# Where the biases of the self attention's queries and keys are added: by a product on TensorE, or in ScalarE's copies

### Which function is being tuned?

```python
x = x + xattn(layernorm(x), ctx_512, Wq, Wkv_expand, Wout)      # keys, values from the context
q = xn @ Wq + bq; k = xn @ Wk + bk; v = xn @ Wv + bv             # xn = layernorm(x)
scores = einsum('bdsh,bdth->bdst', q, k) / 4                     # 16 heads of 64
x = x + (softmax(scores) @ v) @ Wo + bo
x = x + gelu(f16(layernorm(x)) @ W0.T + bias0) @ W1.T + bias1    # 1024 -> 4096 -> 1024
```

### Which lines change?

The two bias rows of the queries and the keys leave the array of bias rows, and the four products that opened their accumulators with them are gone. The two vectors come in turned, as one array of 128 x 2 x 8, by a load of its own. The four copies of the transposes in the self attention are made as four activations of 128x128 each, with the function Identity and the bias as a value for each partition. The values' bias and the others stay as they were.

```diff
--- before.py
+++ after.py
@@ -82,9 +82,7 @@
 B1_ROW = B0_ROW + FFN // HIDDEN
 BO_ROW = B1_ROW + 1
 BV_ROW = BO_ROW + 1
-BQ_ROW = BV_ROW + 1
-BK_ROW = BQ_ROW + 1
-BIAS_ROWS = BK_ROW + 1
+BIAS_ROWS = BV_ROW + 1
 
 
 ACCS = 3
@@ -122,7 +120,7 @@
     return SPLIT_TILES.index(t)
 
 
-def build(nc, x, ctxT, weights, biases, out):
+def build(nc, x, ctxT, weights, biases, turned_biases, out):
     with ExitStack() as stack:
         def sb(name, shape, dt=F32):
             return stack.enter_context(nc.sbuf_tensor(name, shape, dt))
@@ -166,6 +164,7 @@
         bias_raw = v
         bias_parts = sb("bias_parts", [P, HIDDEN], F32R)
         pick = sb("pick", [P, BIAS_ROWS, P], F32R)
+        bias_T = sb("bias_T", [P, 2, KB])
         minus_odd = sb("minus_odd", [P, 1])
         stats = sb("stats", [P, HALVES, 6])
         mv = sb("mv", [P, 2])
@@ -191,6 +190,7 @@
         landed = [sem(f"landed{s}") for s in range(RAW)]
         piece_landed = {(t, n): sem(f"piece_landed{t}_{n}") for t in range(TILES) if pieces(t) > 1 for n in range(pieces(t))}
         hi_done, ready = sem("hi_done"), sem("ready")
+        bias_T_landed = sem("bias_T_landed")
         used = sem("used")
         first_half = sem("first_half")
         acc_taken = [sem(f"acc_taken{n}") for n in range(ACCS)]
@@ -243,6 +243,7 @@
                 load(t)
             sp.wait_ge(raw_cleared, 1)
             sp.dma_start(bias_raw[0:2 * BIAS_ROWS], biases).then_inc(bias_landed, 16)
+            sp.dma_start(bias_T[:], turned_biases).then_inc(bias_T_landed, 16)
             for t in range(C_V, TILES):
                 load(t)
             for n, cols in enumerate(OUT_PARTS):
@@ -339,6 +340,14 @@
 
                 act.wait_ge(t_full, use + 1)
                 nc.scalar.activation(dst[:].rearrange("p k t -> p (k t)"), bank_t[use % 2][:], ACT.Copy).then_inc(t_taken[use % 2], 1)
+
+            def take_biased_T(dst, which, h, use):
+
+                act.wait_ge(t_full, use + 1)
+                for k in range(PAIRS):
+                    last = nc.scalar.activation(dst[:, k], bank_t[use % 2][:, k * P:(k + 1) * P], ACT.Identity,
+                                                bias=bias_T[:, which, h * PAIRS + k:h * PAIRS + k + 1])
+                last.then_inc(t_taken[use % 2], 1)
 
             def exp(n):
 
@@ -397,20 +406,21 @@
             round_to(self_tile(0, 1) + 1)
             take_flat(self_tile(0, 0) + 1, self_acc(0, 0), self_t(0, 0))
             round_to(self_tile(1, 1))
-            take_T(qT, self_t(0, 0))
+            act.wait_ge(bias_T_landed, 16)
+            take_biased_T(qT, 0, 0, self_t(0, 0))
             round_to(self_tile(1, 1) + 1)
             take_flat(self_tile(1, 0) + 1, self_acc(1, 0), self_t(1, 0))
             round_to(self_tile(2, 0))
-            take_T(kT[:, half_blocks(0)], self_t(1, 0))
+            take_biased_T(kT[:, half_blocks(0)], 1, 0, self_t(1, 0))
             round_to(self_tile(2, 0) + 1)
             take_flat(self_tile(0, 1) + 1, self_acc(0, 1), self_t(0, 1))
             round_to(self_tile(2, 1))
-            take_T(qT, self_t(0, 1))
+            take_biased_T(qT, 0, 1, self_t(0, 1))
             exp(2)
             round_to(self_tile(2, 1) + 1)
             take_flat(self_tile(1, 1) + 1, self_acc(1, 1), self_t(1, 1))
             round_to(S_O)
-            take_T(kT[:, half_blocks(1)], self_t(1, 1))
+            take_biased_T(kT[:, half_blocks(1)], 1, 1, self_t(1, 1))
             take_spread(2, 0)
             round_to(S_O + 1)
             take_values(self_tile(2, 0) + 1, self_acc(2, 0), 0)
@@ -845,7 +855,7 @@
             pe.wait_ge(bias_ready, 1)
 
             def self_part(which, h, part, normed=None):
-                row = (BQ_ROW, BK_ROW, BV_ROW)[which], h
+                row = (BV_ROW, h) if which == 2 else None
                 half_tile(self_tile(which, h) + part, self_acc(which, h), part, normed, row)
 
             def self_T(which, h):
@@ -948,13 +958,14 @@
     ])
 
     biases = np.concatenate([np.asarray(b).reshape(-1, HIDDEN) for b in (
-        L0_ffn_bias0, L0_ffn_bias1, L0_attn_bo, L0_attn_bv, L0_attn_bq, L0_attn_bk)]).repeat(2, axis=0)
+        L0_ffn_bias0, L0_ffn_bias1, L0_attn_bo, L0_attn_bv)]).repeat(2, axis=0)
+    turned = np.stack([np.asarray(b).reshape(KB, P).T for b in (L0_attn_bq, L0_attn_bk)], axis=1)
 
     tokens = np.asarray(x).reshape(CORES, P, HIDDEN)
 
     context = np.asarray(ctx_512)[:, :SEQ, :].reshape(CORES, P, CKB, P).transpose(0, 3, 2, 1)
     ins = [{"in_x": np.ascontiguousarray(tokens[c]), "in_ctxT": np.ascontiguousarray(context[c]),
-            "in_weights": weights, "in_biases": biases} for c in range(CORES)]
+            "in_weights": weights, "in_biases": biases, "in_turned": np.ascontiguousarray(turned)} for c in range(CORES)]
 
     nc = bacc.Bacc("TRN2", target_bir_lowering=False, num_devices=1, dynamic_dma_scratch_size=1024)
     args = [nc.dram_tensor(n, a.shape, F32, kind="ExternalInput").ap() for n, a in ins[0].items()]
```

### What did one profiled run look like?

One profiled execution on the slowest core, in us unless ns is written; L12 is line 12 of the kernel. 1 busy time (PEld: TensorE's weight loads), 2 busy tenths in 40 slices (PEclk: granted clock), 3 DMA queues, 4 the chain that ended last, 5 costly groups with the idle time before them and its releaser, 6 DMA issues.

```text
span 197.2 us, 2444 instructions; the slowest of 8 cores (195.5 to 197.2 us)
## 1 busy us (share of the span) xinstructions
PE 174.9 (89%) x964; PEld 135.4 (69%) x964; DVE 160.6 (81%) x127; ACT 136.9 (69%) x124; POOL 8.9 (4%) x19
## 2 busy tenths in 40 slices
PE   0297997979999999999999999999999999866792
PEld 0244884768887888787778887777677778543571
DVE  0526795889798999779997778999989998868794
ACT  2056929364994678688655767898989997565962
POOL 3470000000001000000000001000000000000000
PEclk9999999999999999999999999999999999999998
DMA  5899999999999999999999999799999999999943
GB/s 153 279 319 322 341 347 332 367 324 332 366 337 346 342 346 347 346 339 296 324 334 319 342 354 334 256 291 296 332 331 349 346 324 342 327 352 330 283 167 106
DMA packets 10117, 62.22 MB, mean 316 GB/s; under 512 B 1129, under 2 KB 1513, under 8 KB 3067
## 3 DMA queue, kind: packets, MB, share of 16 engines
q1 hardware_dynamic: 10107, 62.08, 94.2%
HBM read 61.55 MB, written 0.52 MB: 315 GB/s over the span
## 4 chain that ended last, share of the span: by engine, by line
issue 32%; PE 27%; DMA 24%; DVE 9%; ACT 4%; SPq 2%; POOLq 0%; POOL 0%; DVEq 0%
DMA raw<-in_weights 24%; PE acc L668 17%; DVE w_lo L484 7%; PE bank_s L668 4%; ACT w_hi L316 2%; SPq L238 2%; PE bank_av L775 2%; PE bank_av L687 1%; PE bank_t L759 1%; DVE stats L499 1%; DVE res L497 1%; PE acc L678 1%; ACT spread_T L353 1%; DVE halfs L507 1%; PE bank_t L897 0%
## 5 line engine op out<-in xcount | busy, mean ns | idle before, releaser
L484 DVE TENSOR_TENSOR w_lo<-raw,w_hi 128x2048 fp32r<-128x2048 f32 (+2 forms) x62 | 124.7, 2046 | 15.3 <-ACT w_hi L316 15.3
L316 ACT ACTIVATE w_hi<-raw 128x2048 fp32r<-128x2048 f32 (+2 forms) x62 | 106.2, 1725 | 21.4 <-DMA raw<-in_weights 14.5
L668 PE MATMUL acc<-w_hi,xT_hi 128*128 128x512 f32 x124 | 50.0, 403 | 1.4 <-DVE w_lo L484 1.4
L668 PE MATMUL acc<-w_lo,xT_hi 128*128 128x512 f32 x124 | 48.5, 391 | 0.0
L668 PE MATMUL acc<-w_hi,acts 128*128 128x512 f32 x128 | 38.1, 394 | 0.9 <-ACT acts L358 0.9
L668 PE MATMUL bank_s<-w_hi,acts 128*128 128x512 f32 x64 | 25.8, 403 | 5.4 <-DVE w_lo L484 5.4
L668 PEld LDWEIGHTS acc<-w_hi,xT_hi 128*128 128x128 f32 x124 | 23.3, 188 | 7.7 <-issue 2.6
L668 PEld LDWEIGHTS acc<-w_hi,acts 128*128 128x128 f32 x128 | 23.9, 188 | 6.6 <-issue 1.4
L668 PEld LDWEIGHTS acc<-w_lo,xT_hi 128*128 128x128 f32 x124 | 23.3, 188 | 4.4
L668 PE MATMUL bank_s<-w_lo,acts 128*128 128x512 f32 x64 | 25.0, 391 | 0.0
L668 PEld LDWEIGHTS bank_s<-w_hi,acts 128*128 128x128 f32 x64 | 12.0, 187 | 10.7 <-issue 4.8
(11 more groups left out here) (69 smaller groups left out, 135.2 us busy)
## 6 DMA issues: line engine op xcount, KB each, us to landing
raw<-in_weights SPq DMA_DIRECT2D x55, 1024.0 KB, 15.7
raw<-in_weights SPq DMA_DIRECT2D x8, 256.0 KB, 20.7
raw<-in_weights SPq DMA_DIRECT2D x2, 512.0 KB, 23.9
res<-in_x SPq DMA_DIRECT2D x1, 512.0 KB, 4.7
out<-res SPq DMA_DIRECT2D x1, 256.0 KB, 2.1
out<-res SPq DMA_DIRECT2D x2, 128.0 KB, 1.9
ctx_T<-in_ctxT SPq DMA_DIRECT2D x1, 128.0 KB, 5.5
v<-in_biases SPq DMA_DIRECT2D x1, 72.0 KB
```

What stands on the lines that cost most here:

```text
L316: nc.scalar.activation(w_hi[:, slot, part], raw[:, t % RAW, part], ACT.Copy).then_inc(hi_done, 1)
L484: nc.vector.tensor_tensor(w_lo[:, slot, part], raw[:, t % RAW, part], w_hi[:, slot, part].bitcast(F32), ALU.subtract).then_inc(ready, 1)
L668: last = nc.tensor.matmul(bank, tokens, w, start=start and n == 0, stop=stop and n == len(passes) - 1)
```

### How fast was the old version?

| what | value |
|---|---|
| time, median of 3 runs | 198.9 us (198.55 to 199.74) |
| the profiled execution's own time | 198.89 us |
| its span on the slowest core | 197.2 us |
| spans of all cores | 195.5 to 197.2 us |
| TensorE (PE) busy | 174.9 us, 89% of the span |
| VectorE (DVE) busy | 160.6 us, 81% |
| ScalarE (ACT) busy | 136.9 us, 69% |
| DMA queue of the loads and stores | 94.2% of 16 engines' span, 62.08 MB |
| chain that ended last | issue 32%, PE 27%, DMA 24%, DVE 9%, ACT 4% |

### What happened to the run time?

New time over old: 1.0072, so slower.

The kernel after the change takes 200.59 us (median of 20 runs) against 199.07 us (20 runs) before. The ratio is 1.0072, with a 95% interval of 1.0052 to 1.0093: slower by about 1.4 us. In a few of these runs, and in nearly every run of the experiments, which ran on other chips, some cores were granted a clock near 0.86 instead of 1.00, so the ratio leaves such runs out, and the experiments are compared core by core: the mean span of the cores granted 0.97 or more ("full-clock cores") against that of the kernel before on the same chip, with the standard error taken over runs. The time is that of the slowest of eight cores. As a mean, the full-clock cores of the kernel after took 197.0 us over its 20 runs, against 196.2 us for the eight cores of the one profiled execution before: 0.8 us for a core.

What follows compares the result with a forecast made beforehand. The weight stream was taken to bound the kernel from about 30 us, with TensorE pacing it weakly. A gain of 1.2 us less 0.4 us for the load left 0.8 us: 198.1 us, range 197.0 to 199.3 us.

Steps and rivals of the forecast that it cites:

- The new transfer joins the full queue early and costs 0.1 to 0.4 us: In the early load queue: the new transfer of 128 short rows was estimated to cost 0.1 to 0.4 us.
- The removal saves 1.65 us of TensorE: In the self attention: removing four of eight bias products, 3.3 us together, should end the stage about 1.65 us earlier.
- The longer copies lie off the path, except where TensorE waits for the keys before the transposes of the probabilities: ScalarE's copies, 0.5 us longer per transpose, 2 us in all, fall in slack; only the keys' 0.3 us wait may grow 0.5.
- The end moves by what fills the dip of the DMA engines at 124 us: Between 124 and 128 us the DMA share falls to 0.70; the kernel's end gains at most the lost 1.2 us.
- The way to the other side: Strongest contrary case: short rows and longer copies cost more than the one recovered dip, giving 199.4 us.

### Why was the prediction wrong?

Forecast were 198.1 us, a gain of 0.8 us, with a range up to 199.3 us; the kernel took 200.59 us. The main cause is the new load of 128 rows of 64 bytes. Put alone into the kernel before, it made the cores that ran at the full clock 0.9 us slower on one chip and 1.0 us on another (standard errors 0.2); four of them made it 5.4 us. The saving on TensorE that should have stood against it was cancelled by the longer copies.

**The new transfer joins the full queue early and costs 0.1 to 0.4 us.** This is the step that failed: the term was sized from no row of the trace, and the load cost 0.9 to 1.0 us. Its 8 KB would be a fortieth of a microsecond at the stream's rate, but they are 128 rows of 64 bytes. Each transfer leaves sixteen completion marks, and the kernel waits for the last. The middle mark of the next tile of weights hardly moved even with four such loads (21.47 against 21.43 us), while the last one fell behind: it came 4.1 us after the middle with four loads, 1.5 to 1.65 us with one, 0.8 to 1.3 us with none. The weights that ScalarE awaits near 30 us came 1.0 us later on the slowest core and 0.5 us later in the mean of the eight. Nothing made up for it: from there to the second layernorm it is 27.0 us on fourteen of the sixteen cores of the two profiled executions (27.4 and 27.5 us on two), and from that to the third 60.0 us on all.

**The removal saves 1.65 us of TensorE.** Over-sized. It was read from busy times, and those of successive products overlap: products of 0.39 us start every 0.23 us. A bias product in the steady stream costs 0.23 to 0.34 us, and the first of the four stood in a wait: without it TensorE waits 0.43 us for the copy of the normed tokens. The whole gain was 0.55 us in the stage, as the kernel before without the four products shows: 59.4 to 59.5 us between the layernorms instead of 60.0, and a core faster by 0.5 us (standard error 0.25; 0.3 us on another chip).

**The longer copies lie off the path, except where TensorE waits for the keys before the transposes of the probabilities.** The copy's length was estimated well (1.1 us, measured 1.14), and the exception was the very place. It was named, with the right size of 0.5 us, and then left out of the sum. There the copy's extra 0.54 us undid the 0.54 us of lead: the wait grew from 0.25 to 0.80 us, and the stretch stayed at 60.02 us.

**The end moves by what fills the dip of the DMA engines at 124 us.** The dip was no reserve. On the slowest core it deepened from a share of 0.70 to 0.39. It goes with a late third layernorm: over the sixteen cores of the two profiled executions, the share between 120 and 132 us is 0.92 to 1.00 where this layernorm starts before 116.6 us and 0.75 to 0.76 where it starts at 117.8 us. And it doesn't set the end, which came 79.6 us behind the layernorm both on the core with a share of 1.00 and on the one with 0.75.

**The way to the other side** was named: short rows and longer copies cost more than the dip gives. Its size of 199.4 us, just outside the stated range, was too small, since the load cost more than twice the 0.4 us set for it.

What stays open: the load's 0.9 to 1.0 us for a core is less than the 1.4 us of the ratio, whose interval reaches down to 1.0 us. The ratio is that of the slowest of eight cores, though; the mean core of the kernel after was 0.8 us slower, against one execution before. The change without its load was 0.7 us slower than before at the full clock, with a standard error of 0.34 us, and equal on the cores granted a clock near 0.86 (0.1 us faster, standard error 0.2). So taking the load away did not clearly give the time back. Issuing the load nine tiles later cured the wait near 30 us but left the full-clock cores 1.0 us above those of before. The last completion marks fall behind from that later place on, by 0.7 to 1.1 us, which fits a load that costs the same in another place; whether something else of the change costs a little at the full clock isn't settled. It also isn't known which of the sixteen engines lag, nor why.

### What carries over to other kernels?

A small load in a stream that keeps the DMA engines full is not priced by its bytes, nor by the mean of the engines, but by the last of them: 8 KB in 128 short rows cost a core 1 us. Four such loads cost 5.4 us, and the same bytes in 16 rows of 512 bytes each 1.6 us, so few long rows are the layout to try first. Moving it to a later place in the stream did not help; keeping it out of the stream was not tried. The mean DMA share and GB/s don't show the cost; the wait for the next large tile does. A product in a steady stream is worth the distance between two starts, and a gain ends at the next wait for another engine, so lengthening what that engine does just there can cancel it, as 0.54 us did here with a gain of 0.54 us.

### What was not expected of the hardware?

Four loads of 8 KB in rows of 64 bytes delayed the weights by 3.1 us and the full-clock cores by 5.4 us, while the mean DMA share of the stretch fell only to 0.90. Two of the sixteen completion marks of the next tile account for the delay: they came 2.7 and 3.2 us later than without a load, the middle one less than 0.1 us. The same bytes in rows of 512 bytes delayed them by 0.7 us and the cores by 1.6 us, on another chip.

Four activations of 128x128 in a row took 1.14 us where one of 128x512 took 0.60 us, each 369 ns by itself and the starts about 0.26 us apart ((1.14 - 0.37) / 3).
